# Attention with row maxima: diagonal blocks in shared steps, a rotation on other engines, and 32 weight columns in the weighted sums

**Profiler page.** The page is one execution under the profiler, slowest core; times in us unless marked ns, Lnnn a source line. Parts: engine busy times, 40 slices in busy tenths (PEclk is TensorE's granted clock), DMA queues, the critical chain, the costliest instruction groups (busy, mean ns, idle before and its releaser), DMA issues.

```text
span 315.5 us, 6183 instructions; the slowest of 8 cores (309.8 to 315.5 us)
## 1 busy us (share of the span) xinstructions
PE 300.8 (95%) x2338; PEld 173.7 (55%) x2338; DVE 235.6 (75%) x315; ACT 180.8 (57%) x216; POOL 117.3 (37%) x183
## 2 busy tenths in 40 slices
...
GB/s 150 281 29 127 173 160 225 166 184 28 43 219 117 0 2 109 238 29 84 181 144 24 162 161 8 64 61 168 22 137 155 15 25 53 4 67 75 35 0 133
DMA packets 22656, 32.00 MB, mean 101 GB/s; under 512 B 6948, under 2 KB 12708, under 8 KB 22628
## 3 DMA queue, kind: packets, MB, share of 16 engines
...
q10 hardware_dynamic: 512, 0.79, 1.1%
...
## 4 chain that ended last, share of the span: by engine, by line
PE 76%; DMA 7%; DVE 5%; ACT 5%; SPq 3%; issue 2%; POOL 1%; POOLq 0%; DVEq 0%; ACTq 0%
PE psum L759 18%; PE psum L707 11%; PE psum L737 10%; PE psum L602 9%; PE psum L622 5%; PE psum L650 5%; PE psum L714 4%; DVE pmax L1005 4%; ACT pt L871 4%; PE psum L664 4%; DMA su<-oev 3%; DMA sc<-rsum_dram 2%; PE psum L651 2%; PE psum L590 2%; SPq L464 1%
## 5 line engine op out<-in xcount | busy, mean ns | idle before, releaser
L1005 DVE TENSOR_REDUCE pmax<-psum 128x2 f32<-128x1024 f32 (+3 forms) x160 | 172.0, 1113 | 33.1 <-PE psum L714 20.9
L871 ACT ACTIVATE pt<-psum 128x1024 f32<-128x1024 f32 x144 | 142.3, 1029 | 63.1 <-PE psum L737 62.1
L759 PE MATMUL psum<-pt,v_aug 128*17 128x512 f32 (+3 forms) x768 | 78.3, 496 | 1.5 <-ACT pt L871 1.2
L707 PE MATMUL psum<-ks,qs 48*128 48x512 f32 (+3 forms) x384 | 69.1, 384 | 2.2 <-DVE pmax L1005 1.1
L737 PE MATMUL psum<-qs,ks 50*128 50x512 f32 (+3 forms) x384 | 67.2, 389 | 2.6 <-ACT pt L871 0.7
L1153 POOL TENSOR_SCALAR_AFFINE_SELECT pt<-pt 128x256 f32<-128x256 f32 (+1 forms) x48 | 23.0, 482 | 98.7 <-ACT pt L871 98.4
L737 PEld LDWEIGHTS psum<-qs,ks 50*128 50x128 f32 x384 | 33.2, 186 | 40.9 <-ACT pt L871 13.9
L707 PEld LDWEIGHTS psum<-ks,qs 48*128 48x128 f32 x384 | 34.4, 184 | 32.7 <-ACT pt L871 11.1
L714 PE MATMUL psum<-maskr,identr 64*128 64x128 f32 (+1 forms) x384 | 35.4, 261 | 0.0
L714 PEld LDWEIGHTS psum<-maskr,identr 64*128 64x128 f32 x384 | 33.9, 187 | 2.3
L602 PE MATMUL psum<-xnT,wqk 128*128 128x512 f32 x64 | 29.8, 600 | 0.0
...
## 6 DMA issues: line engine op xcount, KB each, us to landing
...
```

The costliest lines, as they stand in the source:

```text
L707: last = nc.tensor.matmul(bank[:, a, n * w:(n + 1) * w], fr(qset[rows, p, i * P:(i + 1) * P]), fr(kset[rows, p, key0:key0 + w]), start=(n ...
L759: last = nc.tensor.matmul(values_of(q, half)[32 * h:32 * h + VC, f:HALF], v_aug[b][:, jj, g * QH + h, :], src[:, a, at:at + HALF - f], sta ...
L871: nc.scalar.activation(pt_of(q, r)[:], bank_of("E", q, r), ACT.Exp, scale=SCORE_SCALE).then_inc(signal["act", "E"], 1)
L1005: nc.vector.tensor_reduce(pmax[:, :, pairs[0]:pairs[-1] + 1, i, c], src, AX, ALU.max).then_inc(signal["dve", "MAX"], 1)
```

**Starting point.**

| what | before |
|---|---|
| time, median of 3 runs | 317.95 us (317.6 to 318.41) |
| the profiled execution's own time | 318.38 us |
| its span on the slowest core | 315.5 us (309.8 to 315.5 over the cores) |
| mean granted TensorE clock of the cores | 0.988 to 0.998 |
| TensorE matmul busy | 300.8 us (95%), 2338 instructions |
| VectorE busy | 235.6 us (75%), 315 instructions |
| ScalarE busy | 180.8 us (57%), 216 instructions |
| GpSimd busy | 117.3 us (37%), 183 instructions |
| chain that ended last, by engine | TensorE 76%, DMA 7%, VectorE 5%, ScalarE 5% |

**Task.**

```python
def reference(x, w_qkv, b_qkv, w_out, b_out, base_w, base_b, lora_A, lora_B, router_w, router_b):
    xn = layernorm(x)                                    # x: (16, 1024, 256), eps 1e-5, no scale or shift
    q, k, v = split(xn @ w_qkv.T + b_qkv)                # 16 heads of 16
    q, k = rope(q, k)                                    # interleaved pairs, angles t / 10000**(2d/16)
    scores = where(causal, q @ k.T / sqrt(16), -inf)     # (16, 16, 1024, 1024)
    attn = (softmax(scores) @ v) @ w_out.T + b_out       # heads joined again before w_out
    gating = softmax(xn @ router_w.T + router_b).astype(bfloat16)        # 8 experts
    lora = einsum('bsr,erd,bse->bsd', xn @ lora_A, lora_B, gating)       # rank 8
    return x + attn + xn @ base_w.T + base_b + 2.0 * lora
```

**Modification.** The maxima of a quad take 18 steps instead of 20. In each half of the blocks, two D steps hold the diagonal 128x128 blocks of two row blocks and both pairs of heads, side by side in two banks. A D step has eight score products of 128 columns and four mask products of 256 columns (the mask now stands in the weights and the identity, 64 columns broadcast over the four blocks, streams). An N step holds 256 keys of one row block for both pairs. An M step holds 128 keys of one row block and 384 of another for one pair, and is reduced in two instructions. F steps hold 512 keys, as before. The partial maxima have three slots instead of two. The other halves of the mask tiles are no longer fetched by four DMAs: GpSimd builds three mask tiles.

PV steps take 32 weight columns instead of 17: the 15 further ones are the values of the next heads (zeros at the end), and the rows that they produce are not read.

In ORDER, the rotation steps QK.1.0 to QK.1.3 of the second batch element move from VectorE to ScalarE (which adds the bias and drains the bank) and GpSimd (which multiplies by the tables), as QK.1.4 to QK.1.7 had been before; the sums sum.1.* remain on GpSimd. The steps of all engines and the banks stand in new orders.

```diff
@@ -20,6 +20,7 @@
 NQ = B * QUADS
 LASTQ = NQ - 1
 VC = DH + 1
+VW = 32
 NML = R + E
 HL = 2
 STACK = 3 * DH
@@ -53,11 +54,17 @@
 
 
 MAXES = []
-for _i in range(BLK):
-    for _c, _key0, _w in [(0, 0, min(_i + 1, HBLK) * P)] + ([(1, HALF, (_i - HBLK + 1) * P)] if _i >= HBLK else []):
-        MAXES += [(_i, _c, _key0, _w, p) for p in ([(0, 1)] if _w <= HALF // 2 else [(0,), (1,)])]
+for _h in range(2):
+    _i0, _key0 = HBLK * _h, HALF * _h
+    MAXES += [("D", [(i, i * P, P, p, (2 * p + i - d) * P) for p in range(PAIRS) for i in (d, d + 1)]) for d in (_i0, _i0 + 2)]
+    if _h:
+        MAXES += [("F", [(i, 0, HALF, p, 0)]) for i in range(HBLK, BLK) for p in range(PAIRS)]
+    MAXES += [("N", [(_i0 + 2, _key0, 2 * P, p, 2 * P * p) for p in range(PAIRS)])]
+    MAXES += [("M", [(_i0 + 1, _key0, P, p, 0), (_i0 + 3, _key0, 3 * P, p, P)]) for p in range(PAIRS)]
+    if _h == 0:
+        NMAX0 = len(MAXES)
 NMAX = len(MAXES)
-NMAX0 = sum(1 for m in MAXES if m[0] < HBLK)
+DIAG_SLOT, SAME_SLOT, FULL_SLOT = 0, 1, 2
 
 
 PIECES = [(0, (0,)), (0, (1,))] + [(q, (0, 1)) for q in range(1, LASTQ)] + [(LASTQ, (1,)), (LASTQ, (0,))]
...
@@ -223,8 +229,8 @@
         sin = sb("sin", [P, T])
         identf = sb("identf", [P, P])
         warm = sb("warm", [P, P], bf16)
-        identr = sb("identr", [P, 2, P])
-        maskr = sb("maskr", [P, 2, P])
+        identr = sb("identr", [P, P])
+        later = sb("later", [P, 3, P])
         sel_values = sb("sel_values", [P, QH, DH])
         sel_sums = sb("sel_sums", [P, QH])
         last_inv = sb("last_inv", [P, 2, HBLK * QH])
@@ -242,7 +248,8 @@
         rots = [sb(f"rot{n}", [P, 2, 2, HALF]) for n in range(ROTS)]
         qs = [sb(f"qs{n}", [P, PAIRS, T]) for n in range(SETS)]
         ks = [sb(f"ks{n}", [P, PAIRS, T]) for n in range(SETS)]
-        v_aug = [sb(f"v_aug{b}", [P, BLK, H, VC]) for b in range(B)]
+        v_rows = [sb(f"v_aug{b}", [P, BLK * H * VC + VW - VC]) for b in range(B)]
+        v_aug = [t[:, 0:BLK * H * VC].rearrange("p (n h c) -> p n h c", h=H, c=VC) for t in v_rows]
         ml = [sb(f"ml{b}", [P, BLK, NML]) for b in range(B)]
         gmax = sb("gmax", [P, BLK])
         glog = sb("glog", [P, BLK, E])
@@ -252,7 +259,7 @@
         gm = sb("gm", [P, BLK, E, R])
         gmT = sb("gmT", [P, BLK // 2, P])
 
-        pmax = sb("pmax", [P, 2, PAIRS, BLK, 2])
+        pmax = sb("pmax", [P, 2, PAIRS, BLK, 3])
         rmax = sb("rmax", [P, HL * QH * BLK])
         mrow = [sb(f"mrow{n}", [HL * QH * BLK, 2, P]) for n in range(2)]
         pt = [sb(f"pt{n}", [P, 2, HALF]) for n in range(PT_RING)]
...
@@ -690,29 +688,28 @@
                 nc.tensor.transpose(bank[0:n, 0:P], rmax[:, 0:n], identf[:]).then_inc(signal["pe", "MT"], 1)
 
             def max_scores(q, m):
-                i, _, key0, w, pairs = MAXES[m]
+                kind, parts = MAXES[m]
                 qset, kset = qs[q % SETS], ks[q % SETS]
                 if m == first_max(q):
                     pe.wait_ge(stack_landed[q], 16 * 8)
                 if (q, m) == (0, 0):
-                    pe.wait_ge(mask_landed, 16 * 4)
+                    pe.wait_ge(mask_ready, 1)
                 if q == 0 and m == NMAX0:
 
                     pe.wait_ge(late_landed, 16 * 8)
                 bank = free_banks("MAX", q, m)
-                diagonal = key0 + w == (i + 1) * P
-                for n, p in enumerate(pairs):
+                for n, (i, key0, w, p, at) in enumerate(parts):
                     for a in range(2):
                         rows = slice(ROWS64 * a, ROWS64 * a + STACK)
-                        last = nc.tensor.matmul(bank[:, a, n * w:(n + 1) * w], fr(qset[rows, p, i * P:(i + 1) * P]), fr(kset[rows, p, key0:key0 + w]),
-                                                start=(n == 0), stop=not diagonal, skip_group_check=True)
-                if diagonal:
+                        last = nc.tensor.matmul(bank[:, a, at:at + w], fr(qset[rows, p, i * P:(i + 1) * P]), fr(kset[rows, p, key0:key0 + w]),
+                                                start=(n == 0), stop=(kind != "D"), skip_group_check=True)
+                if kind == "D":
                     for n in range(2):
                         for a in range(2):
                             rows = slice(ROWS64 * a, ROWS64 * (a + 1))
-                            dst = bank[:, a, 0:len(pairs) * w].rearrange("p (n w) -> p n w", w=w)[:, :, w - P:w]
-                            last = nc.tensor.matmul(dst, fr(identr[rows, n, :]), fr(maskr[rows, n, :]).unsqueeze(1).broadcast_to([ROWS64, len(pairs), P]),
-                                                    start=False, stop=(n == 1), skip_group_check=True)
+                            dst = bank[:, a, :].rearrange("p (n w) -> p n w", w=P)[:, :, n * ROWS64:(n + 1) * ROWS64]
+                            last = nc.tensor.matmul(dst, fr(later[rows, (n - a) % 3, :]), fr(identr[rows, a * ROWS64:(a + 1) * ROWS64]).unsqueeze(1).broadcast_to([ROWS64, len(parts), ROWS64]),
+                                                    start=False, stop=True, skip_group_check=True)
                 last.then_inc(signal["pe", "MAX"], 1)
 
             def scores(q, r):
@@ -756,8 +753,9 @@
                     for h in range(QH):
                         p, a = divmod(h, 2)
                         src, at = (pt_of(q, regions[0]), p * 2 * P) if kind == "C" else (pt_of(q, regions[p]), at_)
-                        last = nc.tensor.matmul(values_of(q, half)[32 * h:32 * h + VC, f:HALF],
-                                                v_aug[b][:, jj, g * QH + h, :], src[:, a, at:at + HALF - f], start=(j == 0), stop=(kind == "C"))
+                        col = (jj * H + g * QH + h) * VC
+                        last = nc.tensor.matmul(values_of(q, half)[VW * h:VW * (h + 1), f:HALF],
+                                                v_rows[b][:, col:col + VW], src[:, a, at:at + HALF - f], start=(j == 0), stop=(kind == "C"))
                 last.then_inc(signal["pe", "PV"], 1)
 
...
@@ -995,14 +993,25 @@
                 nc.vector.tensor_tensor(rows, bank_of(kind, b, c).rearrange("p (n d) -> p n d", d=D), rows, ALU.add).then_inc(signal["dve", kind], 1)
 
             def reduce_scores(q, m):
-                i, c, _, w, pairs = MAXES[m]
+                kind, parts = MAXES[m]
                 dve.wait_ge(*done("pe", "MAX", q, m))
                 if (q, m) == (0, 0):
                     dve.wait_ge(cleared, 1)
                 if m == first_max(q) and q > 0:
                     dve.wait_ge(*made("RM", 0, piece_of(q - 1, 1)))
-                src = bank_of("MAX", q, m)[:, :, 0:len(pairs) * w].rearrange("p a (n w) -> p a n w", w=w)
-                nc.vector.tensor_reduce(pmax[:, :, pairs[0]:pairs[-1] + 1, i, c], src, AX, ALU.max).then_inc(signal["dve", "MAX"], 1)
+                bank = bank_of("MAX", q, m)
+                i, _, w, p, _ = parts[0]
+                if kind == "D":
+                    src = bank.rearrange("p a (k i w) -> p a k i w", k=PAIRS, w=w)
+                    last = nc.vector.tensor_reduce(pmax[:, :, :, i:i + 2, DIAG_SLOT], src, AX, ALU.max)
+                elif kind == "N":
+                    last = nc.vector.tensor_reduce(pmax[:, :, :, i, SAME_SLOT], bank.rearrange("p a (k w) -> p a k w", w=w), AX, ALU.max)
+                elif kind == "F":
+                    last = nc.vector.tensor_reduce(pmax[:, :, p, i, FULL_SLOT], bank, AX, ALU.max)
+                else:
+                    for i, _, w, p, at in parts:
+                        last = nc.vector.tensor_reduce(pmax[:, :, p, i, SAME_SLOT], bank[:, :, at:at + w], AX, ALU.max)
+                last.then_inc(signal["dve", "MAX"], 1)
 
...
@@ -1017,7 +1026,7 @@
                     src = pmax[:].rearrange("p a k i c -> p (a k) i c")[:, :, blocks, :]
                     n, m = QH, HBLK
                 dst = rmax[:, 0:HL * n * m].rearrange("p (h s i) -> p h s i", s=HL, i=m)
-                nc.vector.tensor_reduce(dst, src.unsqueeze(2).broadcast_to([P, n, HL, m, 2]), AX, ALU.max).then_inc(signal["dve", "RM"], 1)
+                nc.vector.tensor_reduce(dst, src.unsqueeze(2).broadcast_to([P, n, HL, m, 3]), AX, ALU.max).then_inc(signal["dve", "RM"], 1)
 
...
@@ -1070,6 +1079,7 @@
             nc.vector.memset(ones, 1.0).then_inc(ones_ready, 1)
             nc.vector.memset(pmax[:], -3e38).then_inc(cleared, 1)
             for b in range(B):
+                nc.vector.memset(v_rows[b][:, BLK * H * VC:], 0.0)
                 last = nc.vector.memset(v_aug[b][:, :, :, DH:VC], 1.0)
             last.then_inc(v_ones_ready, 1)
             for kind, b, idx in ORDER["dve"]:
@@ -1170,7 +1180,7 @@
                 nc.gpsimd.tensor_tensor(bo[:], bo[:], bb, ALU.add).then_inc(signal["pool", "BJ"], 1)
 
             nc.gpsimd.memset(minus_half[:], -0.5)
-            for tile_ in (warm, identf, sel_angles, identr, maskr, sel_values, sel_sums):
+            for tile_ in (warm, identf, sel_angles, identr, later, sel_values, sel_sums):
```

(44 more changed lines are left out.)

53 lines of the change are left out of this document (14 added, 39 removed).

**Predicted.** TensorE was taken to bound 140 to 260 us; -21.6 - 14.1 + 25.6 = -10.1 us of its work, with 1 to 3 us charged for new waits, was put at about -10 us in all: 308 us, range 303.5 to 313.

**Effect.** New time over old: 1.0208, so slower.

| what | before | after |
|---|---|---|
| time, median | 318.18 us (4 runs) | 326.31 us (4 runs) |
| ratio after to before | | 1.0208, 95% interval 1.0125 to 1.029 |
| the profiled execution's own time | 318.38 us | 326.02 us |
| its span on the slowest core | 315.5 us | 324.3 us |
| spans over the cores, median | 313.4 us | 319.1 us |

The kernel is 2% slower where 3% faster was predicted. This is the page of the slowest core after: busy time, the slices that the reader is to compare (TensorE and its granted clock), and the chain that ended last.

The account below looks back on a forecast made before the run.

Parts of the forecast that it names:

- about 10 us of work: Maxima and mask products on TensorE: changes summing to -10.1 us, or -14.2 us at the lower price for 128-column products.
- 1 to 3 us come back as waits for VectorE: Charge for new waits, as VectorE fills to nearly 90% of a shorter period: 1 to 3 us.
- time taken from TensorE there should come off the end, less what VectorE then holds back: From 140 to 260 us, TensorE busy 115.6 of 120 us: its savings shorten the kernel, less VectorE's hold-back.
- the narrow mask products: Mask products of the maxima on TensorE: 256 narrow instructions are removed, saving 21.6 us.
- 64 products of 512 columns: Score products of the maxima on TensorE: these go, at 0.22 us each, saving 14.1 us.
- The 256 new products of 128 columns: Finer score products on TensorE: cost 25.6 us at 0.10 us each, or 21.5 us at 0.084 us.
- the wide mask products: Mask products of the maxima on TensorE: 128 instructions of 256 columns, 13.7 us, are left.
- The two further reductions of VectorE per group of heads: VectorE's maxima, 22 instructions instead of 20: 0.17 us each, 2.7 us over the kernel, off the path.
- The move of the rotations: Second batch, 60 to 140 us, from VectorE to ScalarE and GpSimd: no gain counted, as TensorE is full there.
- The 32 weight columns: Wider weights in the weighted sums: should cost or bring under 1 us.
- product pairs would stop overlapping: Narrow score products' weight loads: 0.184 us for each of 320, adding 27 us, near 335 us; slower overall 0.05.

**Why the prediction was wrong.**

The prediction said: TensorE is the bound, the change takes about 10 us of work from it, 1 to 3 us come back as waits for VectorE, and the kernel goes from 318 to 308 us. It went to 326.3 us, ratio 1.0208 (1.0125 to 1.029).

**The main cause is one step on GpSimd.** The new order puts the first scaling of head outputs, a step of GpSimd, between two groups of causal masks of the fourth group of heads, right where the DMA that it needs has not landed. GpSimd stood 3.94 us for the DMA and 2.37 us for the scaling, with masks behind it for which TensorE waited 2.6 us at 181 us, and TensorE then ran at half clock (1.2 GHz) for 3.4 to 10.2 us on seven of eight cores. With that step alone moved behind the masks the changed kernel took 319.4 us instead of 326.3 us, ratio to before 1.0023 (0.9985 to 1.0061) instead of 1.0208. With that step alone moved forward in the kernel before, that one took 331.4 us instead of 317.3 us. The measured loss is this wait and the clock behind it. That the change then gains nothing has other causes, below.

**The step of the prediction that failed** is "time taken from TensorE there should come off the end, less what VectorE then holds back". It took VectorE as the only engine that could hold TensorE. GpSimd was 40% busy, which says nothing about how late one mask is when a wait for a DMA stands ahead of it. I read the new orders in the diff as moves of rotations and never asked of the scalings and masks what each now stands behind. I also gave the clock no term. The waits alone would be 6.5 us (idle 7.9 to 14.4 us, median of the cores); the stretches at half clock grew by 12 us in the median, which is at most 6 us of lost time.

**The size of the saving was smaller, not absent.** By busy time, counted shape by shape, the maxima and their masks fell from 104.5 to 94.6 us, close to the 10.1 us predicted. That closeness is luck. Counted by line, so that shapes that overlap in one step count once, the same instructions fell from 104.5 to 88.8 us. And products on the two halves of the rows overlap, as do the lines with each other. When each product is charged only up to the start of the next, the maxima took 73.3 us before and 65.4 us in the changed kernel with the first scaling moved, which kept full clock nearly throughout: 7.9 us. Term by term (medians of the cores), the narrow mask products gave 15.3 us where the prediction had 21.6 us, and 64 products of 512 columns gave 9.6 us where it had 14.1 us. The 256 new products of 128 columns cost 14.3 us and not 25.6 us, 0.056 us each and not 0.10 us. These errors stand on both sides of the sum and largely cancel. The shapes that keep their number (256 and 384 columns, and the wide mask products), put at no change, took 2.9 us more. The Trainium skill, page "Perfetto Trace Analysis", section "Tensor Engine Instruction (MATMUL, LD_WEIGHTS)", says that a profiled TensorE end is estimated from the instruction's size and not observed. The trace agrees that busy time is a weak measure here: it gives 9.9 us or 15.7 us for the same saving, by how the instructions are grouped, where the starts give 7.9 us.

**Where those 7.9 us went once the scalings were in better places.** With the first scaling moved behind the masks, and the last scaling moved behind one more mask, the changed kernel took 317.5 us against 317.3 us, ratio 1.0 (0.9963 to 1.0037). In the profiled runs the median core was 2.7 us faster than before (310.6 against 313.4 us), and over all runs of the ratio 2.9 us; idle time took back 3.1 us of the 7.9 (11.0 against 7.9 us), weighted sums 0.8 us (72.9 against 72.1 us), all other products 1.2 us. That adds up to the 2.7 us within rounding. The idle time came back as waits for a DMA (0.7 to 2.4 us), for ScalarE (1.9 to 3.8 us) and for VectorE (2.5 to 3.4 us), while those for GpSimd fell (1.0 to 0.5 us). What the median gained was lost on the slowest core, which ran 13.7 us at half clock. Whether a better order brings it out wasn't tried.

**The other terms.** The two further reductions of VectorE per group of heads were put at 2.7 us in all: with the new maxima alone its busy time went from 235.6 to 239.0 us, 3.4 us more. The 1 to 3 us of new waits for VectorE did not come, as these waits went from 2.5 to 2.8 us in the changed kernel. The move of the rotations was not run alone; between 60 and 140 us TensorE's idle time rose from 0.9 to 1.7 us. The 32 weight columns, put at under 1 us either way, had alone a ratio of 0.9995 (0.995 to 1.004). That product pairs would stop overlapping was the strongest way to slower in the prediction; the 0.0925 us per product of 128 columns (29.6 us busy for 320) refute it. The real way to slower was none of those named.

**What stays open.** The new maxima steps alone, in the old orders with two steps struck out, took 337.0 us, 5.8% more than before, through many waits of 0.3 to 2.2 us and 17 to 34 us at half clock. Not every order suits them, and which place is at fault there was not found, nor what the rotations, left on VectorE in that run, have to do with it. Nor was the second new low stretch of the changed kernel, near 225 us, cured: with the first scaling moved and two output products put ahead of the wait there as well, the time rose from 319.4 to 323.5 us.
